# Logits turned one step later in the head, expert outputs weighed into four buffers and summed in pairs, the last rows stored in two parts

**Profiler page.** The page is one execution under the profiler, slowest core; times in us unless marked ns, Lnnn a source line. Parts: engine busy times, 40 slices in busy tenths (PEclk is TensorE's granted clock), DMA queues, the critical chain, the costliest instruction groups (busy, mean ns, idle before and its releaser), DMA issues.

```text
span 1109.2 us, 31073 instructions; the slowest of 8 cores (1101.9 to 1109.2 us)
## 1 busy us (share of the span) xinstructions
PE 903.6 (81%) x12953; PEld 589.4 (53%) x12953; DVE 606.6 (55%) x1115; ACT 594.4 (54%) x1058; POOL 523.7 (47%) x762
## 2 busy tenths in 40 slices
PE   6467978897897889878988998979889596987847
PEld 2134666676675667657766774333211255555723
DVE  4745655754565665557645645544412575456357
ACT  2445656664665676567556665737678152542230
POOL 5895368743666753587535353544610350430020
PEclk9998689998898999989879987989899655555558
DMA  4769687868968697888777764534442200000000
GB/s 104 178 132 153 150 193 124 160 122 181 153 142 142 122 160 171 162 154 145 141 124 148 137 134 114 130 99 123 111 120 47 56 1 1 1 1 1 1 0 10
DMA packets 216141, 120.58 MB, mean 109 GB/s; under 512 B 183408, under 2 KB 184736, under 8 KB 216002
## 3 DMA queue, kind: packets, MB, share of 16 engines
q1 hardware_dynamic: 216002, 118.60, 52.7%
HBM read 61.52 MB, written 10.89 MB: 65 GB/s over the span
## 4 chain that ended last, share of the span: by engine, by line
PE 43%; DVE 14%; ACT 13%; DMA 10%; issue 9%; POOL 6%; SPq 4%; ACTq 0%; DVEq 0%; POOLq 0%
PE bank L203 18%; PE bank L642 4%; DMA rows<-hidden 4%; DVE dev L904 4%; ACT dev L752 3%; PE bank L629 3%; PE bank L506 2%; ACT rows L811 2%; DMA scale<-rstd_dram 2%; POOL hidden L1149 2%; SPq L388 2%; PE bank L1406 2%; ACT squares L741 2%; DMA rstd_dram<-rstd 2%; DVE half_inv L886 2%
## 5 line engine op out<-in xcount | busy, mean ns | idle before, releaser
L1149 POOL TENSOR_TENSOR hidden<-dev,hidden 128x512 f16<-128x512 f32 x160 | 193.5, 1210 | 231.8 <-ACT hidden L758 229.9
L896 DVE TENSOR_SCALAR dev<-bank,bias 128x512 f32<-128x512 f32 x160 | 119.5, 747 | 169.7 <-PE bank L203 169.2
L752 ACT ACTIVATE dev<-dev,shift,gain 128x512 f32<-128x512 f32 x136 | 110.4, 812 | 172.1 <-DVE dev L904 171.2
L904 DVE TENSOR_TENSOR dev<-dev,scale 128x512 f32<-128x512 f32 x160 | 142.7, 892 | 80.8 <-DMA scale<-rstd_dram 80.1
L741 ACT ACTIVATE squares<-dev 128x512 f32<-128x512 f32 x144 | 89.4, 621 | 54.4 <-DVE dev L896 54.4
L203 PE MATMUL bank<-fwd_y,rows 128*128 128x52 f16 x1536 | 105.2, 229 | 16.1 <-DMA rows<-hidden 13.7
L203 PE MATMUL bank<-hidden,conv_w 128*128 128x512 f16 x384 | 117.7, 419 | 0.2 <-issue 0.2
L203 PE MATMUL bank<-inv_y,half_inv 104*128 104x256 f16 x768 | 117.5, 294 | 0.0
L203 PEld LDWEIGHTS bank<-inv_y,half_inv 104*128 104x128 f16 x768 | 98.9, 148 | 34.7 <-issue 10.9
L203 PEld LDWEIGHTS bank<-fwd_y,rows 128*128 128x128 f16 x1536 | 99.8, 168 | 21.2 <-DMA rows<-hidden 12.8
L506 PE MATMUL bank<-squares,mean_sel 128*32 128x64 f32 x2560 | 77.8, 247 | 39.6 <-ACT squares L741 36.8
(11 more groups left out here) (273 smaller groups left out, 1563.2 us busy)
## 6 DMA issues: line engine op xcount, KB each, us to landing
scale<-rstd_dram SPq DMA_DIRECT2D x160, 256.0 KB, 4.0
mix_w<-in_mix_w SPq DMA_DIRECT2D x16, 624.0 KB, 6.0
mix_w<-hidden SPq DMA_DIRECT2D x132, 64.0 KB, 2.0
rstd_dram<-rstd SPq DMA_DIRECT2D x160, 32.0 KB
spec_dram<-stage SPq DMA_DIRECT2D x32, 156.0 KB, 3.5
mixed<-spec_dram SPq DMA_DIRECT2D x16, 312.0 KB, 3.6
variants<-hidden SPq DMA_DIRECT2D x60, 64.0 KB, 2.0
rows<-hidden SPq DMA_TRANSPOSE x128
```

The costliest lines, as they stand in the source:

```text
L752: act.activation(chunk, chunk, ACT.Gelu if 1 <= P < LAYERS else ACT.Identity, bias=shift[:, P:P + 1], scale=gain[:, P:P + 1]).then_inc(s[" ...
L896: dve.tensor_scalar(dev_chunk(g, t), conv_bank(g, t)[:], 1 / W_SCALE, bias[:, P:P + 1], ALU.mult, ALU.add).then_inc(s["dev_ready"], 1)
L904: dve.tensor_tensor(d, d, scale[n % SCALES][:], ALU.mult).then_inc(s["normed"], 1)
L1149: pool.tensor_tensor(state[:, QCOLS + t * CHUNK:QCOLS + (t + 1) * CHUNK], dev_chunk(g, t), state[:, t * CHUNK:(t + 1) * CHUNK], ALU.subtra ...
```

**Old kernel.**

| what | before |
|---|---|
| time of the profiled execution | 1110.98 us |
| span of its slowest core | 1109.2 us |
| spans of the eight cores | 1101.9 to 1109.2 us |
| PE / DVE / ACT / POOL busy | 903.6 / 606.6 / 594.4 / 523.7 us |
| 700 to 740 us: PE busy, granted clock | 33.35 of 40 us, 0.99 |
| 740 to 784 us: PE busy, granted clock | 42.91 of 44 us, 0.93 |
| 784 to 826 us: PE busy, granted clock | 36.88 of 42 us, 0.88 |
| 866 to 1000 us: PE busy, granted clock | 107.01 of 134 us, 0.50 |
| DVE L2084, weighing one tile, 104x512, median of 20 | 0.679 us |
| DVE L2086, summing one tile's 8 experts, median of 20 | 1.023 us |
| DVE L2094, adding 104x256 | 0.42 us |
| the single store: issued by SyncE at | 1105.82 us |

**Computes.**

```python
def _L0_tok_ref(x, ...):
    ...
    h = gelu(h @ fc1_w + fc1_b)
    h = gelu(h @ fc2_w + fc2_b)
    h = h @ fc3_w + fc3_b
    return h[..., 0]

def _L0_ffn_ref(...):
    ...
    for e in range(E):
        h = jax.nn.gelu(jnp.einsum('bsd,dh->bsh', xn, W1[e]) + b1[e], approximate=False)
        y_e = jnp.einsum('bsh,hd->bsd', h, W2[e]) + b2[e]
        y = y + y_e * w_full[..., e, None]
    return y

def _L1_ffn_ref(...):
    ...
    for e in range(Wd.shape[0]):
        y = H @ Wd[e] + bd[e]
        sel = (assign == e)[:, None]
        out = out + jnp.where(sel, probs[:, e:e + 1] * y, 0.0)
    return out.reshape(orig_shape)

h = _L0_tok_ref(x, ...)
h = jnp.concatenate([cls_tok, h], axis=1)
h = h + _L0_attn_ref(_layernorm(h, axis=-1), ...)
h = h + _L0_ffn_ref(_layernorm(h, axis=-1), ...)
h = h + _L1_attn_ref(_layernorm(h, axis=-1), ...)
h = h + _L1_ffn_ref(_layernorm(h, axis=-1), ...)
return h
```

**Modification.** Three things are changed. In the loop of TensorE's program `turn_tokens` stands at t = 1 instead of t = 0, behind one iteration's convolution and that iteration's part of the head. In both mixtures a tile's expert outputs are weighed into one of four buffers (two in `work`, two in `wide`) instead of two, and the eight outputs of two tiles are summed together in three additions of halves (512, 256 and 128 elements in each of 104 partitions, in place) instead of one reduction for each tile; in the first mixture all tiles of a chunk are weighed first. In the last mixture the residual addition is made for each pair of tiles instead of once for all ten, and the output is stored in two parts, tiles 0 to 7 and tiles 8 and 9. `link` issues an instruction and waits for its end; `do` does not wait.

```diff
--- before.py
+++ after.py
@@ -712,7 +712,7 @@
                 spectral(g, t, 0)
                 spectral(g, t, 1)
                 if g > FORWARD:
-                    if t == 0 and g > FORWARD + 1:
+                    if t == 1 and g > FORWARD + 1:
                         turn_tokens(g - FORWARD - 2)
                     head(g - FORWARD - 1, pairs_at(t))
             if has_forward(g - 1) and has_last_modes(g - 1):
@@ -1340,9 +1340,10 @@
         sp.dma_start(area[0][64:64 + MEM, :].rearrange("p (b n) -> p b n", n=KEYS)[:, :, SEQ:],
                      io["mem_ident"].rearrange("p (b n) -> p b n", n=MEM)).then_inc(s["mem_in"], 16)
 
-        sp.wait_ge(s["stage_done"], 1)
-        sp.dma_start(out, hv).then_inc(s["out_done"], 16)
-        sp.wait_ge(s["out_done"], 16)
+        for t0, t1 in ((0, NT - 2), (NT - 2, NT)):
+            sp.wait_ge(s["stage_done"], t1 // 2)
+            sp.dma_start(out[:, t0:t1], hv[:, t0:t1]).then_inc(s["out_done"], 16)
+        sp.wait_ge(s["out_done"], 32)
 
     EARLY = (NIMG - QI) * SEQ // ROWS
     CHUNKS = [(f * 4, min(4, NT - f * 4)) for f in range(len(TURNS))]
@@ -2078,19 +2079,26 @@
         link(lambda: V.tensor_tensor(wgt, wgt, tmp, ALU.add))
         do(lambda: V.engine_nop(), "route_done")
 
-        def combine(t, ps, taken, yv=yv):
-
-            w = work[0:ROWS, (t % 2) * 512:(t % 2 + 1) * 512]
+        def weigh(t, j, ps):
+
+            w = (work, wide)[j // 2][0:ROWS, j % 2 * 512:(j % 2 + 1) * 512]
             do(lambda: V.tensor_tensor(t3(w), t3(ps[0:ROWS, :]), bc(wgt[:, t], D), ALU.mult), "y_taken")
+
+        def add_experts(t, j, taken, yv=yv):
+
             wait("y_taken", taken)
-            do(lambda: V.tensor_reduce(yv[:, t], w.rearrange("p (e d) -> p d e", e=EXPERTS), AX.X, ALU.add),
-               "y_sum")
+            w = (work, wide)[j // 2][0:ROWS, :].rearrange("p (t c) -> p t c", t=2)
+            for n in (4 * D, 2 * D):
+                link(lambda: V.tensor_tensor(w[:, :, 0:n], w[:, :, 0:n], w[:, :, n:2 * n], ALU.add))
+            do(lambda: V.tensor_tensor(yv[:, t:t + 2], w[:, :, 0:D], w[:, :, D:2 * D], ALU.add), "y_sum")
 
         for c, (t0, k) in enumerate(CHUNKS):
             wait("y_ps", EXPERTS * (c + 1))
             for j in range(k):
-                combine(t0 + j, bank[3 + j], t0 + j + 1)
-            wait("y_sum", t0 + k)
+                weigh(t0 + j, j, bank[3 + j])
+            for j in range(0, k, 2):
+                add_experts(t0 + j, j, t0 + j + 2)
+            wait("y_sum", (t0 + k) // 2)
             link(lambda: V.tensor_tensor(hv[:, t0:t0 + k], hv[:, t0:t0 + k], yv[:, t0:t0 + k], ALU.add))
             center(yv, hv, xv, slice(t0, t0 + k))
 
@@ -2204,9 +2212,12 @@
         do(lambda: V.engine_nop(), "route_done")
         for t in range(NT):
             wait("y_ps", EXPERTS * len(CHUNKS) + t + 1)
-            combine(t, bank[4 + t % 4], NT + t + 1, t3(y_last))
-        wait("y_sum", 2 * NT)
-        do(lambda: V.tensor_tensor(h[:], h[:], y_last, ALU.add), "stage_done")
+            weigh(t, t % 4, bank[4 + t % 4])
+            if t % 2 == 1:
+                add_experts(t - 1, (t - 1) % 4, NT + t + 1, t3(y_last))
+                wait("y_sum", (NT + t + 1) // 2)
+                do(lambda: V.tensor_tensor(hv[:, t - 1:t + 1], hv[:, t - 1:t + 1], t3(y_last)[:, t - 1:t + 1], ALU.add),
+                   "stage_done")
 
     s["y_sum"] = sem("t_y_sum")
     dve_program(None, dry=True)
```

**Outcome.** Change in run time: -0.96%.

The kernel takes 1100.35 us, the median of seven runs (1097.78 to 1106.62), where the kernel before took 1113.37 us in seven runs (1109.49 to 1116.93). The ratio is 0.9904 with a 95% interval of 0.9876 to 0.9933, so the change saves about 10.7 us (7.5 to 13.8); the two medians differ by 13.0 us. The profiled execution after took 1104.85 us. Ratios leave out an execution in which some of the cores ran longer at a lower clock: one of six of the kernel with everything but the turn, one of four of the kernel with the logits first.

A forecast was written before the change was run, and what follows sets the result against it. TensorE was taken to set the pace in all three places. Head 5.5, first mixture 2.4 and last mixture 1.1 sum to 9 us, of which 8.6 was expected: 1105.0 us, range 1099.5 to 1110.5.

The forecast's parts named there:

- 5.5 us for the head: Head: 4.6 us of TensorE's waits at the two turns plus some 1 us of clock, put at 5.5 us.
- 2.4 for the first mixture: First mixture: 1.5 us at the second chunk, 0.5 at the third, 0.4 in the last pair's sums.
- 1.1 for the last: Last mixture: 0.2 us from sums and residual additions, 0.9 us from the smaller last store.
- two waits for the logits: Head, two turns within the loop: TensorE waits 2.92 and 2.15 us for VectorE's logits; 4.6 of 5.1 us taken back.
- 1 us of clock: Head, behind the first wait: six products take 1.49 us instead of 0.82 at half clock; some 1 us comes back.
- the logits are long ready at the later turn: Head: one step later TensorE need not wait for the logits, and the next group's first head products come forward.
- TensorE's entries into the next chunk: First mixture, second chunk: four entries at TensorE's own 1.1 us a tile, 3.3 us instead of 4.87; 1.5 us less.
- the third chunk: First mixture, third chunk: 0.5 us less.
- the last pair: First mixture, the last pair's sums: 0.4 us less.
- the sums matter little: Last mixture: behind TensorE's last tile the additions end at about 1105.6 instead of 1105.79; 0.2 us.
- the store's term: End: the last store, with a fifth of the bytes, may land 0.9 us sooner than the 3.4 us before.
- The way to a loss that I had named: Head: VectorE stalls copying tokens, normalisation slips, longer waits at lower clock; about 1116 us; slower by over 1% 0.04.

**Why the prediction was right, and which of its terms were off.**

The main cause of the gain, about half of it by the stretches, is the place where TensorE turns (transposes) the logits: with that one line changed the kernel took 0.9932 of the time before (0.9907 to 0.9956), about 7.5 us less, and the stretch from the first logits to the third fell from 85.6 to 81.0 us. What the later turn takes away is an idle wait of TensorE and, behind it, time at the half clock (1.2 of 2.4 GHz). With everything else changed and that line left alone the kernel took 0.9960 (0.9934 to 0.9985): 1.9 us less from the first mixture's second chunk of tiles to its third, 1.3 less behind that, and 1.5 less at the end. I had forecast 5.5 us for the head, 2.4 for the first mixture and 1.1 for the last, 9 us in all, and a time of 1105.0 us. The whole change gave about 10.7 us and 1100.35 us, near the low end of my range, and the stretches add up to 10.2.

**The head: the sum was about right (5.5 forecast, 5.0 measured from the first logits to the third and 5.4 to the last turn), its make-up was not, and that it held is partly luck.** I had taken back 4.6 us of two waits for the logits and 1 us of clock. The step that failed is that the logits are long ready at the later turn. At the first turn they were: the wait there, 2.9 us on the slowest core and 3.6 on the mean of the cores, went. The second wait, 2.15 us, grew to 3.8 us on the slowest core and 4.3 on the mean. VectorE adds the bias to the logits behind a normalisation, which waited 4.73 us for its scale; on the slowest core before, VectorE waited for no scale in this step. So the two waits together shrank by 1.3 us and not by 4.6. The time from the second logits to the third still fell by 3.3 us: the four first-layer products of the next group's first two pairs now stand ahead of the turn, and so outside this stretch, which is worth about 2 us by their times in the traces (an estimate).

What came in place of the second wait is the clock, which I had put at 1 us. Between the first logits and the last turn it stood at half for 19.2 us before, on the mean of the cores, and for 10.6 after; with the turn alone changed for 12.5, with everything but the turn for 20.3. If TensorE had been busy all that time, the 8.6 us less would be worth 4.3 us, an estimate from above; no run separates it from the order of the work. What one such stretch costs was measured: with the wait at the first turn left in the kernel before but filled with 12 products thrown away, the five cores on which at most 0.9 us of idle time remained kept the full clock, and this step took 46.8 to 47.1 us; the two on which 2.6 and 2.9 us remained had 6.8 us of half clock, and it took 48.3 and 48.4. In one kernel and one execution the half clock thus costs 1.4 us, nearly the whole 1.66 us that the real change gained in that step. The Trainium skill, page "TensorE: Matmul & The Clock Gate", section "HAM oscillation — how this bites in real kernels", describes a matmul kernel that falls back to the low clock at each of its waits for data. This case agrees in kind: the granted clock was 0.57 over eight microseconds behind a wait of 2.9 us and 1.00 without it, and in the kernel with the filled wait it fell on just the three cores where 1.9 us or more of idle time were left.

**Where the head's gain ended.** The remaining 3.8 us wait looked like a further gain and was none. With the logits put first in VectorE's order the wait vanished, and the stretch from the first logits to the last turn was 118.0 us against 117.1. TensorE then waited 1.5 to 4.1 us for inputs that SyncE loads with 12 issues of 0.63 us in a row. That these issues are the limit is read from the trace and not tested.

**The first mixture: mechanism right, size too small (2.4 forecast, 3.2 measured).** I had said that TensorE's entries into the next chunk follow VectorE's weighing plus reduction, and would run at TensorE's own pace once all four banks are weighed first. They did: four entries within 2.95 us instead of 4.87. I had taken 1.1 us for TensorE's own pace, it is 0.98. With the cheap additions taken out again and the order kept, the stretch from the second chunk to the third was the same 17.78 us (19.70 before), so its gain owes nothing to the additions. At the third chunk the entries took 0.96 us instead of 1.57, and the last pair, from its weighing to the residual addition, 2.83 instead of 3.42; 1.3 us in all, where I had 0.9. The additions are worth 0.41 us of that.

**The last mixture: right that the sums matter little, the store's term too small.** TensorE's last tile sets the end, and from its bias product to the end of the last addition 4.41 us pass instead of 4.48: 0.07 us, where I had 0.2. With a single store put back the end took 7.88 us instead of 6.48, so the split is worth 1.40 us, where I had 0.9. A store of a fifth of the bytes ends 2.06 us after its issue, the whole one after 3.38. The Trainium skill, page "DMA: Bandwidth & Descriptors", section "Anatomy of one DMA — SWDGE (gpsimd) path", puts the fixed part of a transfer issued by GpSimd at about 2.0 us, to which it adds the time of the bytes. The 2.06 us of the small store lie near that, though SyncE issued it; for the whole store of 266 KB the sum of that section would be 2.6 us, an estimate, and the measured 3.38 us decide.

**The way to a loss that I had named** was VectorE held in its copy of the tokens and later convolutions starved. TensorE did wait longer for VectorE at the second turn (3.8 us), but for the logits and not for a convolution's input, and the kernel without this wait was no faster.

**What to carry to other kernels.**

Free a shared buffer in the order in which the other engine asks for it: with all four banks weighed first and summed later, TensorE ran at its own pace here, with the cheap sums and with the dearer ones. Behind a wait of a few microseconds on TensorE look at the granted clock as well, as the half clock that followed such a wait cost 1.4 us more here. The products put into the wait helped only on the cores where they covered it. Before taking out the next wait, ask what its engine will meet right behind it; a wait of 3.8 us was worth nothing here.

**What I had not expected of the hardware.**

The wait at the first turn, 2.9 us on the slowest core, is up to 4.5 us on others of the same execution. So 2.8 us of products filled it on five cores and not on three, and the same program runs one step in 46.8 or 48.4 us. How short a wait may be is not settled: after the change one core still had 3.4 us of half clock behind a wait of 1.1 us for VectorE, while a core with 0.9 us left in the filled run had none. And cores differ by up to 13 us at the head's first product in an unchanged part of the program, more than this change gains in all, while the first mixture's two stretches, before as after, repeat on every core to within 0.02 us of their mean.
